# Scan stage: every eighth unit's product made by GpSimd, layer norms' ln and exp kept in PSUM, skip term on TensorE, residuals on VectorE

## What was changed

- In units 7, 15, 23, ... (24 of the 192 of a pair, `direct`), TensorE no longer spreads the row of B and VectorE no longer multiplies. A DMA spreads the row from a copy of B in DRAM into the new buffer `Bb`, GpSimd multiplies it by `dtx` four units ahead, right behind its state product, and ScalarE copies the result into the PSUM buffer from which the scan reads.
- The layer norms' ln and exp stay in the PSUM bank that holds the variance, and VectorE multiplies by that bank; before, ln moved it to SBUF.
- The skip term is added by TensorE (a diagonal matrix `dD` times x, at the first unit of each block) and no longer by VectorE (`stt`, with a load of x).
- The residuals are added by VectorE from PSUM; before, TensorE added x by an identity matrix and ScalarE moved the sum.
- The C buffers go from six to four, `dt` and `dtx` from two to three, the y buffer from two to one; B is stored to DRAM as C was; the table of places is another.

```diff
-RC = 6
+RC = 4
...
+        def lnorm_dve(e, src, xc, dst, sm, m0, sv, v0, sa, a0):
+            for s in range(2):
+                e.wait_ge(S[sm], m0 + 2 * s + 1)
+                tt(e, halves(xc[s]), halves(src[s]), bank(6, 2, 0, 96), ALU.subtract).then_inc(S[sv], 1)
+                yield
+                e.wait_ge(S[sa], a0 + 3 * s + 3)
+                tt(e, dst[s], quarters(xc[s]), bank(6, 2, 0, 96).rearrange("p u (h w) -> p u h w", w=HW), ALU.mult).then_inc(S[sv], 1)
+                yield
+
+        def lnorm_act(e, xc, sq, sm, m0, sv, v0, sa, a0):
+            for s in range(2):
+                e.wait_ge(S[sv], v0 + 2 * s + 1)
+                e.activation(sq[s], xc[s], ACT.Square).then_inc(S[sa], 1)
+                yield
+                e.wait_ge(S[sm], m0 + 2 * s + 2)
+                e.activation(bank(6, 2, 0, 96), bank(6, 2, 0, 96), ACT.Ln, bias=eps5[0:96, :]).then_inc(S[sa], 1)
+                yield
+                e.wait_ge(S[sa], a0 + 3 * s + 2)
+                e.activation(bank(6, 2, 0, 96), bank(6, 2, 0, 96), ACT.Exp, scale=-0.5).then_inc(S[sa], 1)
+                yield
...
-                stt(e, yr[:, T, :], tB_[:, T, :], dsum[:, T // 2:T // 2 + 1], yr[:, T, :], ALU.mult, ALU.add).then_inc(S["q_vec"], 1)
-                yield
...
-                tt(e, cen[:, T, :], cen[:, T, :], tB_[:, T, :], ALU.mult).then_inc(S["q_vec"], 1)
+                tt(e, halves(cen[:, T, :]), halves(cen[:, T, :]), bank(6), ALU.mult).then_inc(S["q_vec"], 1)
...
+        def residual(e, s, q, bias):
+            e.wait_ge(S["q_x"], 16)
+            e.wait_ge(S["q_mm"], q + s)
+            v = halves(x2[:, s * L:(s + 1) * L])
+            stt(e, v, bank(6, 2, 0, 96), bias[:, :], v, ALU.add, ALU.add).then_inc(S["q_vec"], 1)
...
-                    mm(e, o, ident[0:96, 0:96], x2[:, s * L + u * HALF:s * L + (u + 1) * HALF], True, False)
...
         def heads_dve(e, k, o):
             e.wait_ge(S["h_act"], 4 * k + 2)
-            tt(e, halves(rows[0:64, :]), bank(6, 2, 0, 64), halves(part[:, 0, :]), ALU.subtract).then_inc(S["h_vec"], 1)
+            e.wait_ge(S["h_c"], 32 * k + 32)
+            tt(e, halves(mid[:, :]), bank(6, 2, 0, 64), halves(part[:, 0, :]), ALU.subtract).then_inc(S["h_vec"], 1)
...
+        direct = range(7, U, 8)
...
+            def row_Bb(j):
+                o, T, kk, n = units[direct[j]]
+                if j:
+                    e.wait_ge(S["s_u"], j)
+                if T < 2:
+                    e.dma_start(Bb[:, :], b_dram[o, 2 * kk + T, n].partition_broadcast(128)).then_inc(S["s_Bb"], 16)
...
         def scan_pe(e, i, bg, at):
...
+                skip = lo and o == 0
                 for c0, c1 in ((0, 512), (512, L)):
-                    ins = mm(e, wide(4)[:, c0:c1], ident[:, :], hC[g % 3][:, c0:c1], lo, hi)
+                    if skip:
+                        mm(e, wide(4)[:, c0:c1], dD[:, T // 2, :], xv[0][:, T, c0:c1], True, False)
+                    ins = mm(e, wide(4)[:, c0:c1], ident[:, :], hC[g % 3][:, c0:c1], lo and not skip, hi)
...
-                if g + 2 < U:
+                if g + 2 < U and g + 2 not in direct:
                     row_B(g + 2)
...
         def scan_act(e, i, bg, at):
...
+                if g in direct:
+                    e.wait_ge(S["s_pB"], g // 8 + 1)
+                    e.wait_ge(S["s_scan"], g - 1)
+                    e.activation(wide(2 * (g % 2)), Bb[:, :], ACT.Copy).then_inc(S["s_u"], 1)
...
         def scan_dve(e, i, bg, at):
...
-                e.wait_ge(S["s_B"], g + 1)
-                if g >= 16 and n == 0:
-                    e.wait_ge(S["t_x"], g // 16)
-                tt(e, x, dtx[g // 16 % 2][:, :], x, ALU.mult).then_inc(S["s_mul"], 1)
+                if g not in direct:
+                    e.wait_ge(S["s_B"], made(g)[0])
+                    if g >= 16 and n == 0:
+                        e.wait_ge(S["t_x"], g // 16)
+                    tt(e, x, dtx[g // 16 % 3][:, :], x, ALU.mult).then_inc(S["s_mul"], 1)
...
         def scan_pool(e, i, bg, at):
...
                 tt(e, hC[g % 3][:, :], hh[g % 3][:, :], Cb[g % RC][:, :], ALU.mult).then_inc(S["s_hC"], 1)
+                if g + 4 in direct:
+                    if (g + 4) % 16 == 7 and g > 16:
+                        e.wait_ge(S["t_x"], (g + 4) // 16)
+                    e.wait_ge(S["s_Bb"], b_landed(g // 8))
+                    tt(e, Bb[:, :], dtx[(g + 4) // 16 % 3][:, :], Bb[:, :], ALU.mult).then_inc(S["s_pB"], 1)
```

More of the change, by code:

```diff
@@ L619, in build @@
             Ab = sb("Ab", [128, 2, 4 * NS + 4])
-            ds_ = sb("ds_", [128, 4, 2]); dsum = sb("dsum", [128, 2])
+            dsum = sb("dsum", [128, 2]); dD = sb("dD", [128, 2, 128])
             og = sb("og", [128, 2, 2]); j192 = sb("j192", [128, 192])
             op = sb("op", [128, 2, C]); opb = sb("opb", [96, 1])
-            n2 = sb("n2", [96, 2]); m1 = sb("m1", [96, 384]); m1b0 = sb("m1b0", [128, 3]); m1b = sb("m1b", [128, 3])
+            n2 = sb("n2", [96, 2]); m1 = sb("m1", [96, 384]); m1b = sb("m1b", [128, 3])
             m2 = sb("m2", [128, 3, C]); m2b = sb("m2b", [96, 1])
-            oneF = sb("oneF", [96, 2 * NS]); one = sb("one", [96, 2, NS], BF16); both = sb("both", [96, NS, 2, 64], BF16); less = sb("less", [128, 1])
+            one = sb("one", [96, 2, NS], BF16); both = sb("both", [96, NS, 2, 64], BF16); less = sb("less", [128, 1])
             xv = [sb(f"xv{o}", [128, 3, L]) for o in range(2)]
-            dtb = [sb(f"dt{k}", [128, L]) for k in range(2)]; dtx = [sb(f"dtx{k}", [128, L]) for k in range(2)]
+            dtb = [sb(f"dt{k}", [128, L]) for k in range(3)]; dtx = [sb(f"dtx{k}", [128, L]) for k in range(3)]
             eb = sb("eb", [128, L]); mb = sb("mb", [128, L])
@@ L630, in build @@
             hC = [sb(f"hC{k}", [128, L]) for k in range(3)]; Cb = [sb(f"Cb{k}", [128, L]) for k in range(RC)]
-            yb = [sb(f"yb{k}", [128, L]) for k in range(2)]
+            yb = sb("yb", [128, L])
             stk = [sb(f"stk{o}", [96, 2, L], BF16) for o in range(2)]
-            part = sb("part", [64, 3, L], BF16); rows = sb("rows", [128, L]); xr_ = sb("xr", [56, 2, HALF])
+            part = sb("part", [64, 3, L], BF16); rows = sb("rows", [128, L]); mid = rows[0:64, :]; Bb = sb("Bb", [128, L]); xr_ = sb("xr", [56, 2, HALF])
             tA = sb("tA", [128, 2, 3, L]); tB_ = sb("tB", [128, 3, L]); tC_ = sb("tC", [128, 3, L])
             cen = sb("cen", [128, 3, L])
-            n97 = cen[0:96, 0, 0:97]
+            n97, brow, oneF = cen[0:96, 0, 0:97], cen[0:97, 1, 0:DI], cen[0:96, 2, 0:2 * NS]
+            ipb0, m1b0, ds_ = cen[:, 2, 64:68], cen[:, 2, 72:75], cen[:, 2, 80:88].rearrange("p (k t) -> p k t", k=4)
         used_b0 = signals("b_cst b_exp b_vec b_mm")
@@ L684, in scan_init_dve @@
             tt(e, dsum[:, :], dsum[:, :], ds_[:, 3, :], ALU.add).then_inc(S["b_vec"], 1)
+            e.wait_ge(S["b_vec"], 19)
+            for j in range(2):
+                ts(e, dD[:, j, :], ident[:, :], dsum[:, j:j + 1], ALU.mult).then_inc(S["b_vec"], 1)
             fence(e, "dve")
@@ L723, in inner, with quarters, lnorm_pe @@
             return xp[0:96, s, h0:h1, 1:HW + 1]
+        def quarters(a):
+            return a.rearrange("p (u h w) -> p u h w", u=2, w=HW)
+        def lnorm_pe(e, src, sq, sm, m0, sv, v0, sa, a0):
+            for s in range(2):
+                claim(e, S[sv], v0 + 2 * s + 1)
+                mean_mm(e, src[s], 6, 2).then_inc(S[sm], 1)
+                yield
+                e.wait_ge(S[sa], a0 + 3 * s + 1)
+                claim(e, S[sv], v0 + 2 * s + 2)
+                mean_mm(e, sq[s], 6, 2).then_inc(S[sm], 1)
+                yield
[8 more added lines that the diff above has]
+        def lnorm_act(e, xc, sq, sm, m0, sv, v0, sa, a0):
+            for s in range(2):
+                e.wait_ge(S[sv], v0 + 2 * s + 1)
[3 more added lines that the diff above has]
+                e.activation(bank(6, 2, 0, 96), bank(6, 2, 0, 96), ACT.Ln, bias=eps5[0:96, :]).then_inc(S[sa], 1)
+                yield
+                e.wait_ge(S[sa], a0 + 3 * s + 2)
+                e.activation(bank(6, 2, 0, 96), bank(6, 2, 0, 96), ACT.Exp, scale=-0.5).then_inc(S[sa], 1)
+                yield
         def before_sp(e, i, after=False):
@@ L752, in before_pe @@
             e.wait_ge(S["p_x"], 16)
-            yield from norm_pe(e, half2(x2), half2(lnt), 6, 2, "p_mm", 0, "p_vec", 0, "p_act", 0, claim)
+            yield from lnorm_pe(e, half2(x2), half2(lnt), "p_mm", 0, "p_vec", 0, "p_act", 0)
             for T in range(3):
@@ L777, in before_dve @@
             e.wait_ge(S["p_x"], 16)
-            yield from norm_dve(e, half2(x2), half2(xn), half2(lnt), [inner(0), inner(1)], 6, 2, "p_mm", 0, "p_vec", 0, "p_act", 0, grid)
+            yield from lnorm_dve(e, half2(x2), half2(xn), [inner(s).rearrange("p (u h) w -> p u h w", u=2) for s in range(2)],
+                                 "p_mm", 0, "p_vec", 0, "p_act", 0)
         def before_act(e, i):
```

(102 more changed lines are left out.)

71 lines of the change are left out of this document (26 added, 45 removed).

## The computation

```python
def step(hst, inp):                       # for every position of a direction
    dt_t, x_t, B_t, C_t = inp
    dA = jnp.exp(dt_t[..., None] * A[None])
    dBx = dt_t[..., None] * B_t[:, :, None, :] * x_t[..., None]
    hst = hst * dA + dBx
    y_t = jnp.einsum('bkdn,bkn->bkd', hst, C_t)
    return (hst, y_t)
...
y = ys.transpose(1, 2, 3, 0) + Ds[None, :, :, None] * xs      # the skip term
inv = jnp.flip(y[:, 2:], axis=-1)
ysum = y[:, 0] + undo_colmajor(y[:, 1]) + inv[:, 0] + undo_colmajor(inv[:, 1])
yt = layernorm(ysum.transpose(0, 2, 1), out_norm_g, out_norm_b)
yt = yt * jax.nn.silu(z)
return yt @ out_proj_w.T + out_proj_b
```

## Where the time went without the edit

| what | value |
|---|---|
| time, median of 3 | 28,864.26 us |
| the profiled execution: time, span | 28,846.28 us, 28,844.5 us |
| granted TensorE clock, share of full speed | 0.925 |
| VectorE (DVE) busy | 24,634.2 us, 85% |
| TensorE (PE) busy | 23,144.8 us, 80% |
| GpSimd (POOL) busy | 20,002.2 us, 69% |
| ScalarE (ACT) busy | 14,224.7 us, 49% |

### Its profile

How to read it: one execution, slowest core, us unless ns; L and a number is a source line. 1 busy time by engine, 2 the same in 40 slices (tenths; PEclk the granted TensorE clock), 3 DMA queues, 4 the chain that set the end, 5 groups by cost and what they waited for, 6 DMA issues and landing times.

```text
span 28844.5 us, 240158 instructions
## 1 busy us (share of the span) xinstructions
PE 23144.8 (80%) x76374; PEld 11381.0 (39%) x76374; DVE 24634.2 (85%) x22640; ACT 14224.7 (49%) x18039; POOL 20002.2 (69%) x11077
## 2 busy tenths in 40 slices
PE   7888887778788787888878888778877876888887
PEld 3444443333333333333333333333333333444444
DVE  7888886999899998999989999899989995777776
ACT  5666664444445444454444544444444443444433
POOL 5777775777777777777777777777777773444443
PEclk9999998999999999999999999999999997777887
DMA  1000001555545555555555555555555552111111
GB/s 39 13 13 13 13 13 46 155 154 156 167 152 154 155 158 163 153 156 153 162 158 153 156 154 158 161 153 155 155 164 157 154 156 64 43 42 42 46 43 40
DMA packets 1138698, 3274.92 MB, mean 114 GB/s; under 512 B 165446, under 2 KB 179623, under 8 KB 1100580
## 3 DMA queue, kind: packets, MB, share of 16 engines
q1 hardware_dynamic: 1137444, 3259.83, 37.6%
HBM read 2918.80 MB, written 321.13 MB: 112 GB/s over the span
## 4 chain that ended last, share of the span: by engine, by line
DVE 36%; PE 24%; POOL 15%; ACT 10%; issue 8%; DMA 5%; SPq 1%; DVEq 0%; POOLq 0%; ACTq 0%
PE PS L50 24%; DVE b_hh L1178 20%; DVE PS L54 6%; POOL a_side_acc L54 6%; ACT b_dA L1154 6%; POOL b_hC L54 5%; DMA b_Cb<-c_scratch 3%; DVE PS L64 2%; POOL c_tmp L54 1%; POOL b_dt L54 1%; DVE c_tmp L54 1%; DMA c_x<-out 1%; DVE xn L54 1%; POOL b_dtx L54 1%; DVE b_xp L54 1%
## 5 line engine op out<-in xcount | busy, mean ns | idle before, releaser
L54 POOL TENSOR_TENSOR b_hC<-b_hh,b_Cb 128x784 f32<-128x784 f32 x6144 | 11740.9, 1919 | 4195.4 <-DVE b_hh L1178 3620.2
L1178 DVE TENSOR_TENSOR_SCAN b_hh<-b_dA,PS 128x784 f32<-128x784 f32 x6144 | 10979.7, 1787 | 879.4 <-ACT b_dA L1154 56.9
L50 PE MATMUL PS<-b_hC,ident 128*128 128x512 f32 (+1 forms) x24576 | 9501.6, 509 | 781.6 <-POOL b_hC L54 774.7
L1154 ACT ACTIVATE b_dA<-b_dt,b_Ab 128x784 f32<-128x784 f32 x6144 | 5763.4, 945 | 6300.0 <-DVE b_hh L1178 6102.0
L54 DVE TENSOR_TENSOR PS<-b_dtx,PS 128x784 f32<-128x784 f32 x6144 | 5895.7, 960 | 598.1 <-PE PS L50 593.6
L50 PEld LDWEIGHTS PS<-b_hC,ident 128*128 128x128 f32 x24576 | 4312.5, 194 | 4913.2 <-issue 3134.3
L54 POOL TENSOR_TENSOR a_side_acc<-a_side_acc,a_side_tmp 128x784 f32<-128x784 f32 x1728 | 3233.5, 1876 | 1367.9 <-ACT a_side_tmp L466 1161.4
L50 PE MATMUL PS<-b_stk,b_one 96*128 96x512 bf16 (+1 forms) x8192 | 2159.3, 347 | 2226.0 <-DVE b_hh L1178 1954.7
L64 DVE SCALAR_TENSOR_TENSOR PS<-a_pad,a_ker,PS 128x784 f32<-128x784 f32 x3328 | 3459.5, 1040 | 156.9 <-PE PS L50 36.7
L50 PE MATMUL PS<-a_pad,a_dg 128*128 128x392 f32 x7424 | 2642.1, 513 | 248.6 <-ACT a_o L474 105.6
L50 PEld LDWEIGHTS PS<-b_stk,b_one 96*128 96x128 bf16 x8192 | 582.0, 100 | 4053.4 <-DVE b_hh L1178 3144.1
(11 more groups left out here) (231 smaller groups left out, 27705.9 us busy)
## 6 DMA issues: line engine op xcount, KB each, us to landing
b_Cb<-c_scratch SPq DMA_DIRECT2D x4096, 392.0 KB, 3.5
b_Cb<-c_scratch SPq DMA_DIRECT2D x4096, 196.0 KB, 3.5
x<-out SPq DMA_DIRECT2D x128, 588.0 KB, 4.9
xs_scratch<-b_tA SPq DMA_DIRECT2D x64, 1176.0 KB, 5.9
b_xv<-xs_scratch SPq DMA_DIRECT2D x64, 1176.0 KB, 8.9
y_scratch<-b_yb SPq DMA_DIRECT2D x192, 392.0 KB, 4.1
b_tA<-y_scratch SPq DMA_DIRECT2D x64, 1176.0 KB, 16.0
sz_scratch<-b_tC SPq DMA_DIRECT2D x32, 1176.0 KB, 8.1
```

Of the source, the lines that this page charges most:

```text
L50: return e.matmul(out, lhsT, rhs, start=start, stop=stop, skip_group_check=True)
L54: return e.tensor_tensor(out=out, in0=a, in1=b, op=op)
L1154: e.activation(dA[g % 3][:, :], dtb[g // 16 % 2][:, :], ACT.Exp, scale=Ab[:, o, c_:c_ + 1]).then_inc(S["s_dA"], 1)
L1178: e.tensor_tensor_scan(out=h, data0=a, data1=x, initial=0.0, op0=ALU.mult, op1=ALU.add).then_inc(S["s_scan"], 1)
```

## A guess before measuring

VectorE was taken to set the pace in the scan stage, at 597 us per pair; of 28 us less VectorE time per pair 20 were counted, 32 x 20 = 640 us, giving 28,220 us, range 27,980 to 28,560.

## Measured

New time over old: 1.0016, so close to no change.

| | time, median | against before |
|---|---|---|
| before | 28,853.34 us (18 runs) | |
| after | 28,896.79 us (18 runs) | ratio 1.0016, interval 1.0009 to 1.0023 |

The kernel is 0.16% slower: 43 us, 1.4 us in each of the 32 pairs. The forecast was 28,220 us.

The account below looks back on a forecast made before the run.

Parts of the forecast that it names:

- VectorE's time: Scan stage: 24 products fewer save 23 us per pair, two cheaper grid products 5 us; 28 us less in all.
- The products into the padded grid: On VectorE: two per pair go from 3474 ns to the 960 ns of products with a PSUM input, 5 us less.
- of the 28 us I count 20 realised: Of VectorE's 28 us saved per pair, 20 shorten the kernel: 32 x 20 = 640 us.
- GpSimd's mean fitted: GpSimd's 272 operations per pair, 517 us, fit under VectorE's new 565 us or so, but only just.
- the three buffers for results: GpSimd will run late in bursts, which three results in flight allow only in part.
- the C buffers: With four C buffers instead of six, the 10.2 us wait per pair for C rows may grow by a few us.
- The slower case that was named: GpSimd's product delays its next state product and the scan; every eighth unit costs 1.8 us, saves 0.96: 29,510 us; slower 0.07.

Follow-up runs that it names:

- loads spread: The change with the loads at the start of a pair spread (x at unit 12, gate at 24, next heads' x at 4): 28,656.78 us, ratio 0.9933.

## Review

### Why the prediction was wrong

All figures per pair are of one of the 32 pairs of images, which is 192 units; VectorE's waits are its idle times of over 0.2 us, over pairs 3 to 30 of a trace. A direct unit is one of the 24 per pair whose B product GpSimd makes.

**The main cause.** VectorE's work fell as forecast, and the time did not, because GpSimd had no room for 24 more operations in the bursts in which it got them. Its extra product takes 1.85 us, 768 times. With that product cut to 16 of its 784 columns (the scans of these units then read wrong values), and nothing else altered, the kernel took 28,329 us: 568 us of the change's time are GpSimd's work. Most of it is waits of VectorE, 13.7 us per pair between the two traces. With the product left to VectorE and TensorE, and the rest of the change in place, it took 28,614 us. So this one part cost 282 us, and the other parts gained 236 us; their sum, 46 us, is the slowdown.

**Right: VectorE's time.** Forecast was 28 us less per pair. The products went from 184.3 to 161.4 us, the side work from 30.6 to 28.3, the scans from 343.1 to 342.7, the gaps of under 0.2 us from 24.9 to 21.8: 28.7 us less. That the sum comes out so close is partly luck: the sum of the two orders of y took 3.4 us more per pair and the gaps 3.1 us less, and neither was in the forecast. The products into the padded grid did fall from 3474 to 943 ns in the mean once one input came from PSUM (7.0 to 1.9 us per pair). But 3474 ns is the mean of two cases, 0.95 us and (nearly all the others) about 6.2 us, and it was GpSimd's burst beside the second that cost the time.

**Wrong: "of the 28 us I count 20 realised".** None was. VectorE's waits rose from 30.4 to 59.7 us per pair, 29 us where 8 had been set aside. The prediction named the mechanism, a late GpSimd in bursts, but took it for a small discount because GpSimd's mean fitted (517 us of work in 565; 597 less 28 is in fact 569). The mean was the wrong measure: in the 12,000 us window GpSimd was busy for 10,053 us, so it had idle time left, and still came late; with the four operations of a step placed two or three units apart, the same work took 292 us less.

**Missed: how GpSimd's lateness reaches VectorE.** The prediction spoke only of the three buffers for results, the direct way: the scan waits until GpSimd has used up the state three units back. That wait went from 0 to 12.7 us per pair. The second way runs through TensorE, whose matmuls ran in the program's order: its sum of a state product stands ahead of the row of B for a later unit, so a late state product holds up VectorE's next product though that needs nothing from GpSimd (in one place TensorE waited 2.59 us for the state product, and VectorE 1.45 us for the row of B behind it). TensorE's waits for GpSimd rose from 479 to 1423 us in 12,000 us, and the waits of VectorE's products for TensorE from 18.8 to 33.6 us per pair. With the sum one unit later in TensorE's order the kernel took 28,582 us, 314 us less, and these waits fell to 18.6 us, while the direct wait rose to 21.3. A third way is in VectorE's own instructions: one with both inputs in SBUF can stand until GpSimd's burst is over (last section), 3.4 us more per pair than before.

**Right in direction, sized loosely: the C buffers.** Put at "a few us" per pair; two buffers fewer in the kernel before cost 103 us, 3.2 us per pair.

**The slower case that was named** (every eighth unit pays 1.8 us to save 0.96, 29,510 us) did not happen as a rule: at 14 of the 24 direct units the median step from the scan before was 1.70 us, against 2.79 at the other units of a pair. At the other ten it was 1.83 to 4.95 us. With GpSimd's product cut to 16 columns, seven of these ten took 1.70 us too, so there it was the product that delayed GpSimd's own next state product and so the scan, as the case describes. The loss lay at the places where step operations, the gate's products or the start of a pair came together with it.

**What stays open.** With GpSimd's product nearly free, the kernel was 285 us faster than with no direct units at all, while 768 products of VectorE less are worth 737 us. Its trace has 15 to 19 us more waits per pair than the kernels without direct units, the largest part of them before VectorE's products, for TensorE (27.3 us against 18.8 before and 17.5 without direct units). Whether ScalarE's copy, the loads of B rows or the places chosen for the rest cause them was not tried. Nor were the three improvements (loads spread, step operations apart, sum one unit later) tried together, or on a kernel without direct units, so how much of their 240, 292 and 314 us belongs to GpSimd's extra product is not shown. TensorE's granted clock was 0.914 in the change's trace against 0.925 before and 0.925 with the product cut, and a 128x512 matmul of the sum took 640 ns against 618 before. Whether that is only a result of TensorE's waiting or a part of the loss, no run separates.

### What to carry to other kernels

Work moved to an engine with idle time is free only where that engine's own deadlines have slack. Do not compare means: take the busiest few units, list all that the engine does there, add the new operation, and see whether it is still in time. Look for in-order engines between the receiver and the bottleneck; an instruction that waits for the receiver delays all that is queued behind it. Here, taking it one step later was worth 314 us, about as much as the moved work had cost (282 us). When a change bundles one large move with small ones, judge the large one by leaving it alone out; here the small ones were the gain.

### What the runs showed of the hardware

A VectorE operation with both inputs in SBUF can take far longer than its own work while GpSimd is busy, and one with an input in PSUM did not. The sum of the two orders of y (`b_tA<-b_tA`, both inputs in one SBUF tile) is the same instruction in all kernels, and its mean was 1905 ns before, 3183 ns after, 1847 ns with the GpSimd product cut to 16 columns and 4311 ns without direct units. After and without direct units, in this order:

```profile
L54 DVE TENSOR_TENSOR b_tA<-b_tA 128x784 f32<-128x784 f32 x60 | 191.0, 3183 | 68.1 <-DMA b_tA<-y_scratch 68.1
```

```profile
L54 DVE TENSOR_TENSOR b_tA<-b_tA 128x784 f32<-128x784 f32 x60 | 258.7, 4311 | 6.4 <-DMA b_tA<-y_scratch 6.3
```

The means mix very different cases. In 20 of the 60, in each of these four kernels, no GpSimd instruction ran beside it, and it took 1.6 us. In 6 of the 60 after the change it took 10.8 to 11.5 us, and in 20 of the 60 without direct units 8.6 to 8.8 us. One of the six, after:

```profile
8544.70 1.91 POOL L54 TENSOR_TENSOR b_hC<-b_hh,b_Cb 128x784 f32<-128x784 f32 x1
8546.27 10.80 DVE L54 TENSOR_TENSOR b_tA<-b_tA 128x784 f32<-128x784 f32 x1
...
8546.53 1.89 POOL L54 TENSOR_TENSOR b_dt<-b_dt,b_mb 128x784 f32<-128x784 f32 x1
...
8548.33 1.88 POOL L54 TENSOR_TENSOR b_hC<-b_hh,b_Cb 128x784 f32<-128x784 f32 x1
8550.13 1.88 POOL L54 TENSOR_TENSOR b_dt<-b_dt,b_eb 128x784 f32<-128x784 f32 x1
...
8551.93 1.90 POOL L54 TENSOR_TENSOR b_hC<-b_hh,b_Cb 128x784 f32<-128x784 f32 x1
...
8553.77 1.85 POOL L54 TENSOR_TENSOR b_dtx<-b_dt,b_xv 128x784 f32<-128x784 f32 x1
```

GpSimd works without a pause until 8555.62 us, and VectorE's operation ends at 8557.07, 1.45 us later: in these lines it gets through only once the burst is over. The other way round GpSimd is the one that is held up: before the change, a state product that starts at 8540.56 us, 0.17 us behind the sum of y, takes 3.17 us instead of 1.9. The products with `dtx`, one input in PSUM, kept 959 to 961 ns in all eight kernels.

The Trainium skill, page "SBUF — State Buffer", section "Who interferes with whom", says that a VectorE instruction with two SBUF inputs contends with a GpSimd instruction that reads SBUF. It says that one with at most one SBUF input, outside VectorE's two-port modes, does not. The traces agree: the same product into the grid took 3474 ns in the mean with two SBUF inputs and 943 ns with one. With two inputs in SBUF, half of these products took 0.95 us and nearly all the others about 6.2 us, beside GpSimd operations in a row. What of the 236 us of the smaller parts comes from the move of operands to PSUM was not measured by itself; in the trace without direct units, the products into the grid took 5.1 us per pair less than before and the sum of y 7.1 us more.
